# Selective state scan: how the products with C are divided over VectorE, TensorE and GpSimd

**Profile.** How to read it: one execution, slowest core, us unless ns; L and a number is a source line. 1 busy time by engine, 2 the same in 40 slices (tenths; PEclk the granted TensorE clock), 3 DMA queues, 4 the chain that set the end, 5 groups by cost and what they waited for, 6 DMA issues and landing times.

```text
span 401.8 us, 9545 instructions; the slowest of 8 cores (399.2 to 401.8 us)
## 1 busy us (share of the span) xinstructions
PE 357.9 (89%) x3708; PEld 247.6 (62%) x3708; DVE 299.4 (75%) x517; ACT 255.5 (64%) x577; POOL 89.6 (22%) x112
## 2 busy tenths in 40 slices
PE   2778897999999999995875999887899999999997
PEld 0357555667676766695342666365566766766687
DVE  4964979776999877453579999869876899877542
ACT  1154347788999998611454766217888999998811
POOL 3221200000000690001039998010000000492000
PEclk9988998999999999999696999999999999999999
DMA  5600000300000000000036210000300000000000
GB/s 121 163 0 2 0 3 2 54 1 3 1 2 2 2 2 2 2 3 0 0 38 216 66 55 0 2 2 1 54 2 2 0 3 2 2 1 2 2 3 28
DMA packets 18524, 8.46 MB, mean 21 GB/s; under 512 B 11616, under 2 KB 17312, under 8 KB 18480
## 3 DMA queue, kind: packets, MB, share of 16 engines
q1 hardware_dynamic: 16480, 7.14, 7.6%
q10 hardware_dynamic: 2000, 0.72, 0.8%
HBM read 7.04 MB, written 0.82 MB: 20 GB/s over the span
## 4 chain that ended last, share of the span: by engine, by line
PE 66%; DVE 17%; issue 8%; ACT 3%; POOL 3%; DMA 1%; DVEq 0%; SPq 0%; ACTq 0%; POOLq 0%
PE ps L694 15%; PE ps L663 14%; PE ps L681 7%; PE ps L708 5%; PE ps L646 5%; PE ps L793 4%; PE ps L766 4%; DVE arena L1328 3%; PE ps L799 2%; POOL arena L472 1%; PE ps L912 1%; DVE arena L1336 1%; DVE arena L1298 1%; PE ps L863 1%; DMA x_main<-in_L_attn_x_dram 1%
## 5 line engine op out<-in xcount | busy, mean ns | idle before, releaser
L1148 DVE TENSOR_REDUCE nmax<-ps 128x2 f32<-128x1024 f32 x64 | 78.3, 1223 | 29.4 <-PE ps L663 29.0
L967 ACT ACTIVATE prob<-ps,nmax 128x512 f32<-128x512 f32 x128 | 87.6, 694 | 3.0 <-DVE nmax L1148 2.7
L550 POOL TENSOR_TENSOR arena<-chosen_o,token_of 128x512 f32<-128x512 f32 x32 | 32.9, 1077 | 163.5 <-DVE chosen_o L1239 163.5
L663 PE MATMUL ps<-qk 64*128 64x512 f32 x384 | 61.9, 426 | 2.2 <-ACT prob L967 1.2
L694 PE MATMUL ps<-probT,v_sb 128*64 128x256 f32 x512 | 62.3, 385 | 0.0
L263 DVE COPY probT<-ps 128x512 f32<-128x512 f32 x64 | 43.6, 681 | 6.9 <-PE ps L681 6.9
L681 PEld LDWEIGHTS ps<-ident,prob 64*128 64x128 f32 x1024 | 41.6, 138 | 11.1 <-issue 3.1
L663 PEld LDWEIGHTS ps<-qk 64*128 64x128 f32 x384 | 31.1, 184 | 27.4 <-issue 12.6
L1105 ACT ACTIVATE probT<-ps 128x512 f32<-128x512 f32 x64 | 38.6, 603 | 13.7 <-PE ps L681 13.6
L694 PEld LDWEIGHTS ps<-probT,v_sb 128*64 128x64 f32 x512 | 34.3, 136 | 15.9 <-issue 0.3
L681 PE MATMUL ps<-ident,prob 64*128 64x64 f32 x1024 | 42.5, 222 | 0.7 <-issue 0.7
(11 more groups left out here) (211 smaller groups left out, 573.6 us busy)
## 6 DMA issues: line engine op xcount, KB each, us to landing
region_c<-rows_d SPq DMA_DIRECT2D x6, 512.0 KB, 6.4
region_c<-in_L_ffn_Wq_dram SPq DMA_DIRECT2D x1, 512.0 KB, 13.1
region_c<-in_L_ffn_Wk_dram SPq DMA_DIRECT2D x1, 512.0 KB, 14.2
gates_d<-gate_o SPq DMA_DIRECT2D x2, 256.0 KB, 2.3
chosen_o<-gates_d SPq DMA_DIRECT2D x2, 256.0 KB, 4.3
region_c<-rows_d SPq DMA_DIRECT2D x2, 256.0 KB, 6.8
x_main<-in_L_attn_x_dram SPq DMA_DIRECT2D x2, 128.0 KB, 3.5
region_c<-in_L_ffn_Wv_dram ACTq DMA_DIRECT2D x1, 256.0 KB, 6.9
```

The costliest lines, as they stand in the source:

```text
L550: pool.tensor_tensor(diag_o[:, b * GB:(b + 1) * GB, o], per_token.rearrange("p g (t e) -> p g t e", t=1).broadcast_to([P, GB, TM, E]), tok ...
L663: ins = pe.matmul(ps[:, SB + 2 * w % 4 + o, :], qk[o * DH:(o + 1) * DH, p % 2, 0, l, j * P:(j + 1) * P], qk[o * DH:(o + 1) * DH, p % 2, 1, ...
L967: act.activation(prob[:, v % NB, :], ps[:, SB + v % 4, :], ACT.Exp, bias=nmax[:, p, j, o:o + 1], accum_out=den[:, p, j, o:o + 1]).then_inc ...
L1148: dve.tensor_reduce(nmax[:, p, j, :], ps[:, SB + 2 * w % 4:SB + 2 * w % 4 + 2, :], X, ALU.max, negate=True).then_inc(sem("row_max"), 1)
```

**Timings so far.**

| what | value |
|---|---|
| time, median of 3 runs | 403.47 us |
| the profiled execution's own time | 403.49 us |
| its span in the profile (slowest core, core 4) | 401.8 us |
| spans of the 8 cores | 399.2 to 401.8 us |
| busy over the span: PE, DVE, ACT, POOL | 89%, 75%, 64%, 22% |
| first scan starts, last scan starts | 212.2 us, 256.5 us |
| from 224 to 234 us (10.00 us), busy: PE, DVE, ACT, POOL | 10.00, 10.00, 7.13, 10.00 us |
| from 234 to 244 us (10.00 us), busy: PE, DVE, ACT, POOL | 9.76, 10.00, 6.65, 9.89 us |
| from 244 to 254 us (10.00 us), busy: PE, DVE, ACT, POOL | 9.58, 10.00, 6.20, 5.91 us |

**Task.**

```python
def _L1_attn_ref(x, W_in, conv_w, conv_b, W_x, W_dt, b_dt, A_log, D_param, W_out):
    ...                                      # x_conv, z_branch, dt_low, dt
    Bm = x_dbl[..., DT_RANK:DT_RANK + D_STATE]
    Cm = x_dbl[..., DT_RANK + D_STATE:]
    A = -jnp.exp(A_log)

    def step(h, inp):
        dt_t, B_t, C_t, x_t = inp
        dA = jnp.exp(dt_t[:, :, None] * A[None])
        h = dA * h + (dt_t * x_t)[:, :, None] * B_t[:, None, :]
        y_t = jnp.sum(h * C_t[:, None, :], axis=-1)
        return (h, y_t)
    ...                                      # lax.scan(step) over the tokens
    y = y + x_conv * D_param
    y = y * jax.nn.silu(z_branch)
    return y @ W_out
```

**Patch.** The 16 states are divided anew: 5 states are turned (2, 5, 8, 11, 13) instead of 7, 4 states (1, 6, 10, 14) are multiplied by GpSimd in place with C rows that DMA has broadcast from DRAM to all partitions, and 7 states (0, 3, 4, 7, 9, 12, 15) stay plain instead of 9. The diagonals of the turned states are built by ScalarE, four activations of 128x128 each, in two parts between decays. GpSimd does the read of a step four drives later. TensorE sums a step two steps behind the newest one instead of one.

```diff
...
         NB, PROBT = 4, 16
         UN = NS * HALVES
         NSC, NDC, NBR = 8, 2, 8
-        TURNED = (1, 3, 5, 7, 9, 11, 13)
-        PLAIN = tuple(n for n in range(NS) if n not in TURNED)
-        EARLY_DIAGS = 1
-        DIAG_AFTER = {4: 1, 7: 2, 10: 3, 13: 4, 16: 5, 19: 6}
+        TURNED = (2, 5, 8, 11, 13)
+        BY_POOL = (1, 6, 10, 14)
+        PLAIN = tuple(n for n in range(NS) if n not in TURNED + BY_POOL)
+        DIAG_AT = {max(1, HALVES * n - 2) + part: (k, part) for k, n in enumerate(TURNED) for part in range(2)}
+        POOL_READ_LAG = 4
         ROWS_BY_DMA = ((2, 3), (3, 4), (4, 6), (6, 8), (8, 10), (10, 12), (12, 14), (14, 16))
         TOP_PARTS = 6
         QUANT_PARTS = 12
...
         gate_o = sb("gate_o", [P, J, H * E])
         chosen_o = sb("chosen_o", [P, S])
         gates_d = nc.dram_tensor("gates_d", (S, H * E), F32).ap()
-        rows_d = nc.dram_tensor("rows_d", (NS, S), F32).ap()
+        rows_d = nc.dram_tensor("rows_d", (2 * NS, S), F32).ap()
         mix = sb("mix", [P, S])
         g_top = sb("g_top", [P, S // E])
         g_first = sb("g_first", [P, S // E], U16)
...
             return sum(HALVES for n in TURNED if n < v // HALVES) + (v % HALVES if v // HALVES in TURNED else 0)
+        def c_place(n):
+            k = BY_POOL.index(n)
+            return region_a[:, (5 + k) * S:(6 + k) * S] if k < 3 else ring[:, NSC * S:(NSC + 1) * S]
+        def reads_before(v, states):
+            return sum(HALVES for n in states if n < v // HALVES) + (v % HALVES if v // HALVES in states else 0)
         def b_place(n):
             return mb["first_rows"][:, n, :] if n < 2 else mb["b_rows"][:, (n - 2) % NBR, :]
...
                     if i == 0:
                         sp.wait_ge(sem("dt_low"), 1)
-                        sp.dma_start(rows_d, mb["nT"][RANK:RANK + NS, :]).then_inc(sem("rows_out"), 16)
+                        sp.dma_start(rows_d, mb["nT"][RANK:XD, :]).then_inc(sem("rows_out"), 16)
                         sp.wait_ge(sem("rows_out"), 16)
                         for k, (a, b) in enumerate(ROWS_BY_DMA):
                             if b - 2 > NBR:
...
                             sp.dma_start(mb["b_rows"][:, (a - 2) % NBR:(a - 2) % NBR + b - a, :],
                                          rows_d[a:b, :].rearrange("(a n) s -> a n s", a=1).broadcast_to([P, b - a, S])).then_inc(
                                 sem(f"rows_in_{k}"), 16)
+                            if k in (0, 3, 5, 6):
+                                c = BY_POOL[(0, 3, 5, 6).index(k)]
+                                sp.dma_start(c_place(c), rows_d[NS + c:NS + c + 1, :].broadcast_to([P, S])).then_inc(
+                                    sem(f"C_row_in_{c}"), 16)
                 for j in range(J):
                     wait_taken(sp, "out_rows", j, NJ - 1)
                     sp.dma_start(out[0, j * P:(j + 1) * P, :], x_main[:, j, :]).then_inc(sem("x_out"), 16)
...
                         token_of[:, :].rearrange("p (g t e) -> p g t e", g=1, e=1).broadcast_to([P, GB, TM, E]),
                         ALU.mult).then_inc(sem("diag_o"), 1)
-                def state_diagonal(k):
-
-                    pool.tensor_tensor(
-                        mb["C_diag"][:, k],
-                        ident[:, :].rearrange("p (j c) -> p j c", j=1).broadcast_to([P, J, P]),
-                        mb["C_cols"][:, :, TURNED[k]:TURNED[k] + 1].broadcast_to([P, J, P]),
-                        ALU.mult).then_inc(sem("C_diag"), 1)
+                def read_by_pool(v):
+                    pool.wait_ge(sem(f"C_row_in_{v // HALVES}"), 16)
+                    pool.wait_ge(sem("state"), v + 1)
+                    place = mb["scan"][:, v % NSC, :]
+                    pool.tensor_tensor(place, place, c_place(v // HALVES), ALU.mult).then_inc(sem("read_pool"), 1)
                 pool.memset(ident[:, :], 0.0).then_inc(sem("fills"), 1)
                 pool.memset(pow_half[:, :], -0.5).then_inc(sem("fills"), 1)
...
                                                    D_sb[:, :].rearrange("p (h c) -> p h c", c=1).broadcast_to([P, HALVES, P]),
                                                    ALU.mult).then_inc(sem("D_diag"), 1)
                             if u == SCAN_AT:
-                                wait_taken(pool, "m_cols", 0, 0)
-                                for k in range(EARLY_DIAGS):
-                                    state_diagonal(k)
-                                for v in range(UN):
-                                    if v not in DVE_DRIVES:
+                                for v in range(UN + POOL_READ_LAG):
+                                    if v < UN and v not in DVE_DRIVES:
                                         drive(pool, v, sem("drive_pool"))
-                                    if v in DIAG_AFTER:
-                                        state_diagonal(DIAG_AFTER[v])
+                                    if v >= POOL_READ_LAG and (v - POOL_READ_LAG) // HALVES in BY_POOL:
+                                        read_by_pool(v - POOL_READ_LAG)
                         else:
                             for h in range(2):
                                 if u == NORM_AT[h][1]:
...
                     c = turned_steps(v)
                     n, h = divmod(v, HALVES)
                     pe.wait_ge(sem("stateT"), c + 1)
-                    pe.wait_ge(sem("C_diag"), TURNED.index(n) + 1)
+                    pe.wait_ge(sem("C_diag"), 2 * TURNED.index(n) + 2)
                     for j in range(J):
                         ins = pe.matmul(ps[:, YB + h, j * P:(j + 1) * P], mb["stateT"][:, c % 2, j * P:(j + 1) * P],
                                         mb["C_diag"][:, TURNED.index(n), j, :], start=False, stop=False)
...
                 def sum_state(v):
                     n, h = divmod(v, HALVES)
-                    pe.wait_ge(sem("read"), v + 1 - turned_steps(v))
+                    if n in PLAIN:
+                        pe.wait_ge(sem("read"), reads_before(v, PLAIN) + 1)
+                    else:
+                        pe.wait_ge(sem("read_pool"), reads_before(v, BY_POOL) + 1)
                     pe.matmul(ps[:, YB + h, :], ident[:, :], mb["scan"][:, v % NSC, :], start=False,
                               stop=(n == NS - 1)).then_inc(sem("summed"), 1)
...
                     wait_taken(pe, "m_dt", HALVES - 1, 0)
                     for h in range(HALVES):
                         pe.matmul(ps[:, YB + h, :], mb["D_diag"][:, h, :], mb["conv"][:, h, :], start=True, stop=False)
-                    for v in range(UN + 1):
+                    for v in range(UN + 2):
                         if v < UN and v // HALVES in TURNED:
                             turn_state(v)
-                        if v == 0:
+                        if v < 2:
                             continue
-                        n, h = divmod(v - 1, HALVES)
+                        n, h = divmod(v - 2, HALVES)
                         if n in TURNED:
-                            read_turned(v - 1)
+                            read_turned(v - 2)
                         else:
-                            sum_state(v - 1)
-                            if h == 1 and PLAIN.index(n) + 2 < len(PLAIN):
+                            sum_state(v - 2)
+                            if h == 1 and n in PLAIN and PLAIN.index(n) + 2 < len(PLAIN):
                                 c_row(PLAIN.index(n) + 2)
                 pe.wait_ge(sem("ident"), 1)
...
                     act.activation(mb["decay"][:, v % NDC, :], mb["th"][:, h, :], ACT.Exp,
                                    scale=A_neg[:, h, n:n + 1]).then_inc(sem("decay"), 1)
+                def state_diagonal(k, part):
+                    if k == 0 and part == 0:
+                        wait_taken(act, "m_cols", 0, 0)
+                    for j in range(J // 2 * part, J // 2 * (part + 1)):
+                        ins = act.activation(mb["C_diag"][:, k, j, :], ident[:, :], ACT.Copy,
+                                             scale=mb["C_cols"][:, j, TURNED[k]:TURNED[k] + 1])
+                    ins.then_inc(sem("C_diag"), 1)
                 def take_turned(v):
                     c = turned_steps(v)
                     act.wait_ge(sem("state_turned"), c + 1)
...
                     for v in range(UN + 3):
                         if v < UN:
                             decay_of(v)
+                        if v in DIAG_AT:
+                            state_diagonal(*DIAG_AT[v])
                         if v >= 3 and (v - 3) // HALVES in TURNED:
                             take_turned(v - 3)
```

**Forecast.** The prediction took VectorE to bound the state scan. From 403.5 us it subtracted 2.3 us for four reads and added 0.5 us for scans waiting on ScalarE's late decays: 401.7 us, within 400.3 to 404.3.

**Outcome.** Change in run time: -0.41%.

| | before | after |
|---|---|---|
| time, median | 403.35 us (7 runs, 402.89 to 404.41) | 401.60 us (7 runs, 400.77 to 402.58) |
| ratio after / before | | 0.9959, 95% interval 0.9944 to 0.9974 |
| the profiled execution's own time | 403.49 us | 400.77 us |
| its span (slowest core) | 401.8 us (core 4) | 399.0 us (core 2) |
| first scan to the start of the gating of y, all cores | 48.0 us on five cores, 48.2 us on three | 45.9 to 46.0 us |

The change makes the kernel 0.41% faster, 1.65 us by the ratio (1.0 to 2.3 us by its interval). The last two rows of the table are worked out core by core from the first scan's start, the start of the gating of y (the first work that needs all 32 summed steps) and the core's span.

What follows compares the result with a forecast made beforehand.

Steps and rivals of the forecast that it cites:

- The price of a read: State scan, VectorE: one read moves the next scan by 0.58 us; four fewer reads save 2.3 us.
- That VectorE has no gap: State scan: VectorE has no gap from 212 us to the last read; 32 scans and 18 reads make 46.3 us.
- That the stage stands in the end in full: Scan stage between two attention layers that need its whole output: the 2.3 us saved should reach the kernel's end.
- What ScalarE gives back: State scan, as around step 15: a late decay makes a scan wait about 0.4 us, perhaps twice; 0.5 us added.
- it keeps up: State scan, GpSimd: 31 drives and 8 reads at 1.10 us are 43 us in a stage of 44, just enough.
- it is off the path during the scan: State scan, TensorE: it loses four turned steps and is less loaded; no time given.
- two steps of lag spare it waits for ScalarE's copies: State scan, TensorE: summing two steps behind saves it waiting for ScalarE's copies; no size given.
- The rival that its clock would stay at the lower level longer for lack of work: Early scan: TensorE's clock, granted at 0.66, stays low longer, delaying ring tiles and next layer's start; no size or chance.
- The chances: Whole kernel: faster by over 0.5% 0.45, within 0.5% 0.39, slower 0.16.
- The sum: Whole kernel: 403.5 us before, less 2.3 us for reads, plus 0.5 us for late decays, makes 401.7 us.

**Why the prediction was right.**

**The main cause.** The kernel got 0.41% faster (403.35 to 401.60 us; ratio 0.9959, 0.9944 to 0.9974) because VectorE, which bounds the state scan with hardly a gap, multiplies 14 tiles by C instead of 18 (such a multiplication is called a read). It is shown from both sides. The kernel before with just four of those multiplications left out, and all else as before, took 401.13 us. The changed kernel with eight put back on VectorE (22 in all), and all else as changed, took 405.86 us. In the traces the stage from the first scan to the gating of y lasts 48.0 to 48.2 us with 18 reads, 45.6 us with 14 in the old arrangement, 45.9 to 46.0 us with 14 in the new one, and 50.3 to 50.4 us with 22.

**The price of a read: right.** It was taken as what one read adds to the distance between two scans, 0.58 us, and not its duration of 0.66 us, since VectorE's instructions overlap at their ends. Eight reads cost 4.8 us by experiment, 0.60 us each; by durations it would have been 5.3 us. The missing 0.02 us is in the scan ahead of a read, which takes 1.13 to 1.14 us of the queue where a scan ahead of a scan takes 1.12. Four reads were forecast to save 2.3 us; left out by themselves they shortened the stage from 48.0 to 45.6 us, 2.4 us, and in the changed kernel a new wait takes 0.3 us of that back.

**That VectorE has no gap: nearly right.** On three of the eight cores of the kernel before, the slowest among them, one scan starts 0.16 us late for a decay, and their stage is 48.2 us instead of 48.0. The forecast added 32 scans and 18 reads up to 46.3 us and called that the length of the stage. It is the time to about the end of the last read; up to the gating of y it is 1.7 us more, mostly a wait of 1.5 us for TensorE's last sums that is there with every number of reads.

**That the stage stands in the end in full: right.** From the gating of y to the end each core takes 141.3 to 141.5 us before and after. The ratio gives 1.65 us (1.0 to 2.3), in which the 2.1 us of the traces lies.

**What ScalarE gives back: right in place, too large in size.** It was forecast that a decay would come late where half a diagonal and the copy of a turned tile fall between two decays while VectorE has scans without reads, at step 15, for 0.4 us and perhaps twice, 0.5 us in the sum. (The diagonals carry C for the states that TensorE transposes, the turned ones.) It came at step 15, once, on every core. With 16 of the 20 diagonal activations left out, the gap vanished and the stage was 45.6 us, 0.3 us less, so the term measured 0.3 us. About 0.15 us of the difference at step 15 is the mistake that the forecast avoided for VectorE: it put ScalarE's decay at 0.69 us and its copy at 0.58 us, which are durations, where the next activation starts after 0.63 and 0.48 us (229.81 to 230.44, 231.02 to 231.50). From the start of that decay to the end of the late one the forecast's figures give 0.69 + 0.56 + 0.58 + 0.69 = 2.52 us, and it took 2.37. Its estimate of 0.28 us for a small activation was close to the 0.29 us of queue that one took (its duration is 0.39 us). The other nine half diagonals made no scan late: ScalarE still waits 12.1 us for VectorE in the changed kernel (14.4 us before, both on the slowest core).

**GpSimd: right that it keeps up, with a sum that was right by luck.** Its reads were priced like its drives (its products of dt·x with a row of B), at the drive's duration of 1.10 us, 43 us in all. A read lasts 1.28 us, so that was too little; but GpSimd's instructions overlap too, so durations are too much. Eight drives in a row took 8.47 us and two reads 2.50 us, which is 1.05 and 1.22 us of queue each: 31 × 1.05 + 8 × 1.22 = 42.3 us. The two errors nearly cancel. No scan waited for a drive, and GpSimd itself waited 1.3 us for free tiles, where it waits 10.8 us without the reads.

**TensorE: right that it is off the path during the scan.** The step "two steps of lag spare it waits for ScalarE's copies" holds (2.5 us of such waits before weight loads against 4.0 us with the lag undone), and these waits cost nothing: with TensorE one step behind again the kernel took 401.23 us and the stage the same 45.9 us. The rival that its clock would stay at the lower level longer for lack of work did not happen: in the window from 214 to 224 us the granted clock was 0.76 to 0.96 after and 0.66 to 0.91 before, over the eight cores, and 1.00 from 224 us to the end of the scan on the slowest core of both. A harm of that kind can be seen in the kernel before, by a late copy and not by late ring tiles as the rival had it: its three cores with the lowest clock in that window, 0.66 to 0.72, are the three with the late scan, whose decay stood behind a copy that had waited for TensorE's transpose. Whether the change raised the clock is not shown; with four reads left out of the kernel before, and TensorE's transposes as they were, it was 0.81 to 0.94 and no scan was late.

**The chances.** The sum said 1.8 us or 0.44% faster, while the chances leaned a little to more than 0.5%. The sum was the better guide.

**What to carry to other kernels.**

When one engine's queue has no gap over a stage, price an instruction that leaves it by how much later the next one starts, not by its duration, and multiply: counted from 48.0 us with 18 reads, 0.58 us a read gives 45.7 us with 14 and 50.3 us with 22, and 45.6 us (45.9 us where a new wait came in) and 50.4 us were measured. Price every queue in this way, also those beside it: here ScalarE's was priced by durations, and its term came out too large. A gap costs more than the idle time in the profile, since the overlap is lost with it (0.20 us idle, 0.31 us of stage). A relief of an engine beside it (here a longer lag) may halve that engine's waits in the trace and still be worth nothing, so look for which waits end at the bounding engine. For work moved to an engine with a shallow buffer towards the bounding one, as ScalarE's two decay banks, look for a run of short steps of the bounding engine, here scans without reads, in which two pieces of extra work fall between two decays: that is the only place where it showed, and it cost 0.31 us for 5.8 us moved (20 activations at 0.29 us of queue each).

**What the runs showed of the hardware.**

VectorE's scans and reads did not slow while GpSimd worked beside them without a pause, but other instructions of VectorE did, just ahead of the scan. VectorE, core 2, after:

```profile
206.74 0.43 DVE L1340 TENSOR_SCALAR arena<-arena 128x512 f32<-128x512 f32 x1
207.20 0.69 DVE L1345 SCALAR_TENSOR_TENSOR m_xpad<-arena 128x512 f32<-128x512 f32 x1
...
208.26 1.20 DVE L1340 TENSOR_SCALAR arena<-arena 128x512 f32<-128x512 f32 x1
209.49 1.46 DVE L1345 SCALAR_TENSOR_TENSOR m_xpad<-arena 128x512 f32<-128x512 f32 x1
210.99 0.69 DVE L473 TENSOR_TENSOR arena<-m_xpad,region_b 128x512 f32<-128x512 f32 x1
```

GpSimd at the same time:

```profile
207.97 2.44 POOL L473 TENSOR_TENSOR arena<-m_xpad,region_b 128x512 f32<-128x512 f32 x2 [12.00 <-DVE m_xpad L1345]
211.03 1.60 POOL L473 TENSOR_TENSOR arena<-m_xpad,region_b 128x512 f32<-128x512 f32 x1 [0.63 <-DVE m_xpad L1345]
212.60 1.09 POOL L473 TENSOR_TENSOR arena<-m_xpad,region_c 128x512 f32<-128x512 f32 x1
```

The same two instructions take 0.43 and 0.69 us with GpSimd idle, and 1.20 and 1.46 us across its two drives; the drive that GpSimd starts at 211.03, just after VectorE's own drive at 210.99, takes 1.60 us where the next takes 1.09. In the scan both engines are busy nearly all the time, and a scan takes 1.12 us of the queue, the same as in the kernel before when GpSimd has ended its work (three scans in 3.36 us from 249.03 us, core 0, where GpSimd ends at 249.44). The slowed instructions have all their wide inputs in SBUF; the scan takes its decay, and the read its row of C, from PSUM. The Trainium skill, page "SBUF — State Buffer", section "SBUF: two separate sides", says that VectorE and GpSimd share a pair of ports as an exclusive lock for a whole instruction, which on VectorE's side concerns instructions in a two-port mode or with two SBUF inputs against a GpSimd instruction that reads SBUF. The trace agrees on both sides: 0.69 against 1.46 us with two SBUF inputs, and no change with one in PSUM. The instruction of 0.43 us has a single wide input, and the trace does not show its mode. No run moved an input from one memory to the other, so that this is the cause is argued and not shown.

A scan of 512 elements moves VectorE's queue by 1.12 us and a product of 512 by 0.58 us. The Trainium skill, page "DVE: opcode table, instruction layouts, handler registers and perf-mode slots", section "6. Datapath and trigger behaviour", says that the built-in scan runs at half throughput; the ratio here, 1.12 / 0.58 = 1.9, agrees.

GpSimd's product in place takes 1.28 us where its product of two other tiles takes 1.10 us, of the same shape and type. Whether that is the place, the operands' addresses or the work of VectorE at the same time was not tried.
